# Scale and shift of the layer normalisations made by GpSimd with its power operation

### What does this kernel compute?

```python
def _layernorm(x, axis=-1, eps=1e-05):
    m = jnp.mean(x, axis=axis, keepdims=True)
    v = jnp.var(x, axis=axis, keepdims=True)
    return (x - m) / jnp.sqrt(v + eps)

x = L0_attn_x                                     # (4, 512, 128) float32
x = x + _layernorm(_L0_attn_ref(_layernorm(x), ...))
x = x + _layernorm(_L0_ffn_ref(_layernorm(x), ...))
...                                               # layers 1 and 2 in the same way
x = x + _layernorm(_L3_attn_ref(_layernorm(x), ...))
x = x + _layernorm(_L3_ffn_ref(_layernorm(x), ...))
```

### What was edited?

The square root of ScalarE and the reciprocal and shift of VectorE go. GpSimd waits for the statistics of a group and makes, in four small operations on 128x4 values, minus the mean, the variance plus epsilon, its power of minus one half, and their product, the shift. Its additions to the residual stand between these in program order: the addition of group n-1 behind the scales of group n, and the scales of round "x" from the fifth iteration on. The loops of VectorE and ScalarE become shorter by an iteration or two.

```diff
--- before.py
+++ after.py
@@ -80,6 +80,7 @@
         self.xnT = self.sb(ctx, "xnT", [P, B * S], F32)
         self.ident = self.sb(ctx, "ident", [P, P], F32)
         self.eps = self.sb(ctx, "eps", [P, 1], F32)
+        self.minus_half = self.sb(ctx, "minus_half", [P, 1], F32)
         self.dve = Chain(nc, ctx, "dve_chain")
         self.act = Chain(nc, ctx, "act_chain")
         self.pool = Chain(nc, ctx, "pool_chain")
@@ -128,6 +129,7 @@
         @block.vector
         def _(ve):
             net.dve.link(ve, ve.memset(net.eps[:, :], EPS))
+            net.dve.link(ve, ve.memset(net.minus_half[:, :], -0.5))

         @block.gpsimd
         def _(po):
@@ -144,8 +146,7 @@

     nc = net.nc
     ROUND = ("y", "x")
-    stats_ready, dev_ready, scaled, normed = ([net.sig(f"{n}_{r}") for r in ROUND]
-                                              for n in ("stats_ready", "dev_ready", "scaled", "normed"))
+    stats_ready, scaled, normed = ([net.sig(f"{n}_{r}") for r in ROUND] for n in ("stats_ready", "scaled", "normed"))
     normed_rest = net.sig("normed_rest")
     BY_ACT = TB // 2
     x_added, xt_ready, stored = net.sig("x_added"), net.sig("xt_ready"), net.sig("stored")
@@ -155,7 +156,6 @@
             line.allocate(ctx)
         st = net.sb(ctx, f"bn_stats{k}", [P, 2, T, 6])
         mv = net.sb(ctx, f"mean_var{k}", [P, 2, T, 2])
-        sd = net.sb(ctx, f"deviation{k}", [P, 2, T])
         rs = net.sb(ctx, f"inv_deviation{k}", [P, 2, T])
         shift = net.sb(ctx, f"shift{k}", [P, 2, T])
         xt_ps = net.ps(ctx, f"xt_ps{k}", 4)
@@ -181,13 +181,6 @@
                     last = ve.bn_aggr(mv[:, r, t, :], st[:, r, t, :])
                 last.then_inc(stats_ready[r].sem, 1)

-            def scales(r, g):
-
-                ve.wait_ge(dev_ready[r].sem, dev_ready[r].at(g + 1))
-                net.dve.link(ve, ve.reciprocal(rs[:, r, tiles(g)], sd[:, r, tiles(g)]))
-                ve.scalar_tensor_tensor(out=shift[:, r, tiles(g)], in0=mv[:, r, tiles(g), 0], scalar=-1.0,
-                                        in1=rs[:, r, tiles(g)], op0=ALU.mult, op1=ALU.mult).then_inc(scaled[r].sem, 1)
-
             def normalize_rest(g):

                 ve.wait_ge(scaled[1].sem, scaled[1].at(g + 1))
@@ -196,30 +189,25 @@
                                             ALU.mult, ALU.add)
                 last.then_inc(normed_rest.sem, 1)

-            for n in range(B + 5):
+            for n in range(B + 3):
                 if post and n < B:
                     if net.gather:
                         net.gather(ve, n)
                     stats(0, n)
-                if post and 0 <= n - 1 < B:
-                    scales(0, n - 1)
                 if pre and 0 <= n - 3 < B:
                     if post:
                         ve.wait_ge(x_added.sem, x_added.at(n - 2))
                     stats(1, n - 3)
                 if pre and 0 <= n - 4 < B:
-                    scales(1, n - 4)
                     normalize_rest(n - 4)
+            if pre:
+                normalize_rest(B - 1)
             if pre:
                 ve.wait_ge(xt_ready.sem, xt_ready.at(B))
                 ve.tensor_copy(*columns(B - 1)).then_inc(turned_dve.sem, 1)

         @block.scalar
         def _(ac):
-            def deviation(r, g):
-                ac.wait_ge(stats_ready[r].sem, stats_ready[r].at(g + 1))
-                ac.activation(sd[:, r, tiles(g)], mv[:, r, tiles(g), 1], ACT.Sqrt, bias=net.eps[:, :]).then_inc(dev_ready[r].sem, 1)
-
             def normalize(r, g):
                 ac.wait_ge(scaled[r].sem, scaled[r].at(g + 1))
                 src = (net.y, net.x)[r]
@@ -228,31 +216,40 @@
                                          scale=rs[:, r, t:t + 1])
                 last.then_inc(normed[r].sem, 1)

-            for n in range(B + 6):
+            for n in range(B + 4):
                 if post and n < B:
-                    deviation(0, n)
-                if post and 0 <= n - 1 < B:
-                    normalize(0, n - 1)
+                    normalize(0, n)
                 if pre and 0 <= n - 3 < B:
-                    deviation(1, n - 3)
-                if pre and 0 <= n - 4 < B:
-                    normalize(1, n - 4)
-                if pre and 0 <= n - 5 < B - 1:
-                    ac.wait_ge(xt_ready.sem, xt_ready.at(n - 4))
-                    ac.copy(*columns(n - 5)).then_inc(turned_act.sem, 1)
+                    normalize(1, n - 3)
+                if pre and 0 <= n - 4 < B - 1:
+                    ac.wait_ge(xt_ready.sem, xt_ready.at(n - 3))
+                    ac.copy(*columns(n - 4)).then_inc(turned_act.sem, 1)
             if line:
                 line.scalar(ac)

-        if post or line:
-            @block.gpsimd
-            def _(po):
-                if post:
-                    for g in range(B):
-                        po.wait_ge(normed[0].sem, normed[0].at(g + 1))
-                        po.tensor_tensor(net.x[:, tiles(g), :], net.x[:, tiles(g), :], net.y[:, tiles(g), :], ALU.add)\
-                            .then_inc(x_added.sem, 1)
-                if line:
-                    line.split(po)
+        @block.gpsimd
+        def _(po):
+            def scales(r, g):
+
+                po.wait_ge(stats_ready[r].sem, stats_ready[r].at(g + 1))
+                po.tensor_scalar(shift[:, r, tiles(g)], mv[:, r, tiles(g), 0], -1.0, None, ALU.mult)
+                net.pool.link(po, po.tensor_scalar(rs[:, r, tiles(g)], mv[:, r, tiles(g), 1], EPS, None, ALU.add))
+                net.pool.link(po, po.tensor_tensor(rs[:, r, tiles(g)], rs[:, r, tiles(g)], net.minus_half[:, 0:1].broadcast_to([P, TB]), ALU.pow))
+                po.tensor_tensor(shift[:, r, tiles(g)], shift[:, r, tiles(g)], rs[:, r, tiles(g)], ALU.mult).then_inc(scaled[r].sem, 1)
+
+            def add(g):
+                po.wait_ge(normed[0].sem, normed[0].at(g + 1))
+                po.tensor_tensor(net.x[:, tiles(g), :], net.x[:, tiles(g), :], net.y[:, tiles(g), :], ALU.add).then_inc(x_added.sem, 1)
+
+            for n in range(B + 4):
+                if post and n < B:
+                    scales(0, n)
+                if pre and 0 <= n - 4 < B:
+                    scales(1, n - 4)
+                if post and 0 <= n - 1 < B:
+                    add(n - 1)
+            if line:
+                line.split(po)

         if pre:
             @block.tensor
@@ -287,7 +284,7 @@

     for r, on in enumerate((post, pre)):
         if on:
-            for s in (stats_ready[r], dev_ready[r], scaled[r], normed[r]):
+            for s in (stats_ready[r], scaled[r], normed[r]):
                 s.close(B)
     x_added.close(B if post else 0)
     xt_ready.close(B if pre else 0)
```

### What did one profiled run look like?

The page is one execution under the profiler, slowest core; times in us unless marked ns, Lnnn a source line. Parts: engine busy times, 40 slices in busy tenths (PEclk is TensorE's granted clock), DMA queues, the critical chain, the costliest instruction groups (busy, mean ns, idle before and its releaser), DMA issues. The chain is left out here.

```text
span 1690.7 us, 49024 instructions
## 1 busy us (share of the span) xinstructions
PE 1296.4 (77%) x19728; PEld 792.5 (47%) x19728; DVE 1073.6 (64%) x3470; ACT 782.9 (46%) x1360; POOL 388.4 (23%) x611
## 2 busy tenths in 40 slices
PE   4699999554999996989339999966877946189883
PEld 2144445331444445779213444444467832158782
DVE  5588884456788865234578888742654673754564
ACT  3156666341566665435414666663653532332122
POOL 3211110123111111514351111110230011433232
PEclk9599999655899997999676999978877977669996
DMA  3322220314222202111232222114221000122002
GB/s 104 109 78 77 79 76 12 114 36 133 74 79 80 80 28 109 59 40 33 74 121 78 83 83 85 42 19 26 105 34 21 0 3 0 59 86 81 18 27 81
DMA packets 80169, 106.78 MB, mean 63 GB/s; under 512 B 28890, under 2 KB 62346, under 8 KB 78832
## 3 DMA queue, kind: packets, MB, share of 16 engines
q1 hardware_dynamic: 58507, 61.37, 11.9%
q0 software_dynamic: 17488, 40.28, 9.0%
q10 hardware_dynamic: 3989, 2.59, 0.6%
HBM read 82.00 MB, written 23.91 MB: 63 GB/s over the span
## 5 line engine op out<-in xcount | busy, mean ns | idle before, releaser
L839 DVE CUSTOM_DVE_ANT_0 biased_scores<-scores_ps,bias_strip 128x512 f32<-128x512 f32 x768 | 498.5, 688 | 129.7 <-PE scores_ps L721 105.2
L812 ACT ACTIVATE probs_t<-scores_t_ps 128x1024 f32<-128x1024 f32 x384 | 392.5, 1023 | 174.6 <-PE scores_t_ps L773 174.2
L721 PE MATMUL scores_ps<-k_split,q_split 48*128 48x512 bf16 x768 | 282.5, 418 | 71.8 <-DMA q_split<-q_scr 55.1
L729 PE MATMUL scores_t_ps<-q_split,k_split 51*128 51x512 bf16 x768 | 252.3, 397 | 0.0
L792 PE MATMUL out_t_ps<-probs_t,v_head 128*32 128x128 f32 x6144 | 243.2, 274 | 0.1
L773 PE MATMUL scores_t_ps<-bias_rows,flip 96*32 96x512 bf16 (+14 forms) x3072 | 221.1, 360 | 0.0
L792 PEld LDWEIGHTS out_t_ps<-probs_t,v_head 128*32 128x32 f32 x6144 | 177.7, 110 | 49.6 <-issue 1.2
L721 PEld LDWEIGHTS scores_ps<-k_split,q_split 48*128 48x128 bf16 x768 | 67.3, 94 | 240.3 <-DVE neg_max L839 109.9
L1505 POOL DMA_INDIRECT pairs<-slot_result,slot_token x66 | 64.8, 982 | 158.0 <-DVE slot_result L1817 158.0
L1024 POOL DMA_DIRECT2D bias_rows<-bias_parts_scr x48 | 33.1, 690 | 277.0 <-PE scores_t_ps L773 277.0
L773 PEld LDWEIGHTS scores_t_ps<-bias_rows,flip 96*32 96x32 bf16 x3072 | 46.6, 95 | 106.7 <-issue 106.7
(11 more groups left out here) (354 smaller groups left out, 2314.4 us busy)
## 6 DMA issues: line engine op xcount, KB each, us to landing
bias_strip<-bias_scr POOLq DMA_DIRECT2D x48, 448.0 KB, 3.9
bias_rows<-bias_parts_scr POOLq DMA_DIRECT2D x48, 186.0 KB, 5.1
slots<-in_slot_fill SPq DMA_DIRECT2D x2, 2275.0 KB, 13.7
q_split<-q_scr SPq DMA_DIRECT2D x93, 48.0 KB
k_split<-k_scr SPq DMA_DIRECT2D x90, 48.0 KB
q_scr<-parts SPq DMA_DIRECT2D x12, 256.0 KB, 2.2
k_scr<-parts SPq DMA_DIRECT2D x12, 256.0 KB, 2.7
paths<-in_fir SPq DMA_DIRECT2D x3, 1024.0 KB, 8.1
```

The costliest lines, as they stand in the source:

```text
L721: pe.matmul(s_ps[:, w, :], qs[u][rows, y * P:(y + 1) * P], ks[u][rows, y // TB * S:(y // TB + 1) * S], start=True, stop=True).then_inc(sco ...
L729: pe.matmul(st_ps[:, 2 * (g % 2) + w, :], ks[u][rows, y * P:(y + 1) * P], qs[u][rows, y // TB * S:(y // TB + 1) * S], start=True, stop=Fal ...
L812: ac.activation(probs[:, j % 2, kt, :, :], st_ps[:, 2 * (g % 2):2 * (g % 2) + 2, :], ACT.Exp, scale=-1.0).then_inc(probs_made.sem, 1)
L839: ve.tensor_tensor_reduce(out=biased[:, w, :], in0=s_ps[:, w, :], in1=reversed_row(strip[u], last), scale=1.0, scalar=3e38, op0=ALU.add, o ...
```

### What were the times without the change?

| | |
|---|---|
| median of 3 runs | 1688.77 us (1688.74 to 1693.43) |
| the profiled execution: its time, its span | 1692.49 us, 1690.7 us |
| mean granted TensorE clock | 0.857 |
| busy PE / DVE / ACT / POOL | 1296.4 / 1073.6 / 782.9 / 388.4 us |
| one normalisation stage (the one between the first two sublayers), first statistics to last copy | 299.31 to 316.76 us |
| square roots of round "x" and "y", line 221 | 9.3 us in stages "_f", 8.2 us in stages "_a" |
| table loads of ScalarE at line 221 | 7, 1283 ns each |

### What was predicted before the run?

GpSimd, at about 2.3 us a group against ScalarE's 1.73, was to become the bound of round "y". From 1688.8 us, plus 12 for six stages, minus 2 behind the mixtures of experts, it forecast 1699 us, range 1685 to 1726 us.

### What happened to the run time?

The kernel now needs 3.5% more time.

The kernel became slower: 1750.22 us (median of 6 runs, 1746.21 to 1753.75) against 1690.54 us for the kernel before in the same comparison, a ratio of 1.0351 with a 95% interval of 1.0331 to 1.0371. The profiled execution took 1749.25 us, with a span of 1747.4 us (1690.7 before) and a mean granted clock of 0.847 (0.857 before).

What follows compares the result with a forecast made beforehand.

Steps and rivals of the forecast that it cites:

- The price of a group of scales on GpSimd: Four small GpSimd operations per group: 0.65 us for three plain ones and gaps, a guessed 0.35 us for the power, 1.0 us.
- The cost of a stage at a price of 1.0 us: Stages between sublayers: last addition 1.3 us later, last scales of round "x" 0.7 us more; 2 us each, 12 us in six.
- Behind the mixtures of experts: Two stages bound by VectorE at about 3 us a group: the change gives back about 1 us each, 2 us in all.
- The first stage: The first normalisation stage was expected to come out even, with no gain or loss.
- Table loads: Loads for the root go, but lie at the start of a stage beside the first statistics: nothing counted.
- Over 1 us the time goes to 1725 us and beyond: Warning on the slow side: if the power on GpSimd takes over 1 us, the kernel takes 1725 us or more.

### Why was the prediction wrong?

Main cause: a power of 128x4 takes 1.04 us on GpSimd, and in the normalisation stages GpSimd became the engine that every other one waits for. There are 64 groups of scales (the four small operations on 128x4 values that make the scale and shift of a normalisation) in the nine stages, 8 in each of the seven middle ones and 4 in the first and in the last, and each has one power on that path. With the power replaced by an addition of the same shape (0.20 us), and the four operations still on GpSimd, the time was 1704.17 us, 1.0101 times the kernel before; with the power it was 1.0351 times. So the power itself makes 2.5 of the 3.5 per cent, and the move of the four small operations to GpSimd the rest. In the profiled executions the power's share is larger: 47.1 of the 55.5 us by which the nine stages grew. With the power made twice, the stages grew by another 68.3 us, against 64 x 1.12 = 71.7 us for one more power and its gap in each group.

Point by point:

- **The price of a group of scales on GpSimd** was put at 1.0 us: 0.65 us for three plain operations and gaps, and a guess of 0.35 us for the power, which no row of the kernel before priced. This is the term that failed. Alone, a group took 1.95 us, from 301.00 to 302.95: the power 1.04 us, the plain operations 0.25, 0.23 and 0.20 us, the gaps 0.23 us. The power missed by 0.69 us, the rest by 0.26 us. The nearest rows, products and casts of 128x16 at about 0.2 us, bound a plain operation and say nothing of a power.
- **The cost of a stage at a price of 1.0 us** was worked out as 2 us for six stages, with 1 us back in each of the two behind a mixture of experts. The kernel without the power had a group of just 1.00 us, so it tests this step by itself. Its stage behind the first attention was 1.54 us longer than before (18.99 against 17.45 us), that behind the first mixture of experts 0.74 us shorter (21.88 against 22.62 us), and its nine stages 8.4 us longer in sum, against the 10 us of the prediction. So the mechanism was right, GpSimd as the new bound of the round that ends in the additions to the residual, and its result was off through the price. Between the medians the difference was 15.7 us and not 8.4 us; the profiled execution without the power was the fastest of its four and the one before among the slower, and where the rest of the 15.7 us lies is not shown.
- **Behind the mixtures of experts** 2 us were to come back. That holds only for the short group, where 0.74 and 0.6 us did. With 1.95 + 1.26 us GpSimd needs 3.2 us a group, more than VectorE's 3 us, and these stages became 5.09 and 2.12 us longer.
- **The first stage**, called even, was 1.70 us longer with the power and 1.00 us shorter without it.
- **The stage behind the first feed-forward** grew most, by 9.12 us, and by 2.8 us without the power, 1.3 us more than the stage before it in both. In the kernel before, GpSimd's first addition there ran at 356.05, 8.3 us after the first statistics, and the normalisation by ScalarE went ahead meanwhile. With the change the first scales need GpSimd, which began at 365.48, 8.0 us after the first statistics at 357.5, and nothing went ahead. This late start was in the trace of before, and the prediction did not use it. Its cause was not tested.
- **Table loads** were counted as nothing. The seven ahead of the square roots fell to one ahead of line 215, and all of ScalarE's from 23 to 15. What they were worth was not measured apart: in the stages the loss covers any gain, and the sublayers were 1.0 us longer in sum.
- **"Over 1 us the time goes to 1725 us and beyond"** named the right danger, but the range ended at 1726 us, and a power of 1.04 us, just over that mark, made 1750.22 us. For 1.95 us a group, the same path gives, from GpSimd's occupation alone by 8 groups and 4 additions, 8 x 1.95 + 4 x 1.3 = 20.8 us of a stage, and the trace shows 21.1 us (301.00 to 322.12) with gaps of at most 0.1 us. That the kernel became slower, as forecast with a chance of 0.63, came through this wait for GpSimd and was not luck; its size was missed.

That the additions share the path was shown apart: with them moved to VectorE, and the power left, the kernel took 1727.52 us (ratio 1.0235), 20 us less than with the change by the ratios. They ran for 0.69 us on VectorE where GpSimd needs 1.26 us. The Trainium skill, "GPSIMD Engine Reference", section 3.1 on elementwise work, has GpSimd at about half of VectorE's rate in such an addition of 2,048 values a partition; with 0.69 against 1.26 us for 512 values this case agrees.

What was not tried: making the power of several groups at once, a power on VectorE, and the old square root with only the other small operations on GpSimd. The single powers (0.58, 1.02 and 2.89 us for 1, 4 and 16 values a partition) say that joining groups would save only the fixed part, an estimated 0.4 us an instruction.

### What carries over to other kernels?

Before work moves to an engine that looks idle, add up what it would do in the one stage that matters: GpSimd was busy in 23% of the span, yet with the scales in it, it filled the stage from the first group to the last. A price taken from a neighbour holds for the same operation only; a power cost five times a product of the same shape, so an operation without a row deserves a range as wide as its unknown, multiplied by how often it stands on the path (here 64 times). And when an operation cannot be priced from the profile, one instruction of it in the idle time at the start of a kernel prices it.

### What did the runs show of the hardware?

- GpSimd's power of float32: 0.58 us for 128x1, 1.02 us for 128x4 and 2.89 us for 128x16, 0.15 to 0.16 us for each further value of a partition. A product of the same shapes took 0.19 to 0.22 us.
- Some operations of GpSimd and VectorE hold each other up. A product of 128x4 on GpSimd took 0.66 us in place of 0.20 us when it began just after a VectorE addition of two inputs, and ended 0.07 us behind it. The other way round, in the changed kernel two normalisations by VectorE took 1.53 us in place of 0.60 us beside an addition on GpSimd, as these rows of its timeline show:

```profile
314.55 1.26 POOL L242 TENSOR_TENSOR x_res<-x_res,y_sub 128x512 f32<-128x512 f32 x1
...
314.63 1.53 DVE L188 TENSOR_SCALAR y_sub<-x_res,inv_deviation_f,shift_f 128x128 f32<-128x128 f32 x2 [3.94 <-POOL shift_f L238]
```

The addition ends at 315.81. The first of VectorE's two ends at 315.89, after 1.26 us, and the second at 316.16, after the 0.34 us that it takes alone. The Trainium skill, "SBUF — State Buffer", section "SBUF: two separate sides", calls the port pair that the two share a lock that is held for a whole instruction; both places agree with it. VectorE's statistics were not held up: in the kernel before, 58 of them (128x128, one input) began beside an addition of GpSimd and took 0.276 us in the median, as the 198 others did.

- GpSimd started late in one stage. Behind its one reduction across partitions, in the first feed-forward, its next counted operation came 8.0 us after the first statistics of the stage and 7.9 us after a MODIFY_POOL_CONFIG of its queue, which the profile shows at 357.6. In the kernel before the two were at 347.8 and 356.05, 8.3 us apart, and without the power at 349.4 and 357.3. In the first stage, with no such reduction ahead of it, the first scales began at 8.95, as soon as their statistics were there and 1.1 us after the same instruction. That the reduction is what delays the next operation is likely from this, and was not tested.

```profile
331.05 0.38 POOL L1085 PARTITION_ALL_REDUCE w_absmax<-w_absmax  x1 [8.93 <-issue]
365.48 0.26 POOL L235 TENSOR_SCALAR shift_a<-mean_var_a 128x4 f32<-128x4 f32 x1 [34.05 <-issue]
```
